# The second feed-forward layer by blocks of the hidden width in f16 halves, all masks on GpSimd, and the first weights in two loads

### What is the reference?

```python
xn = layernorm(x)
q, k, v = rope(xn @ wq.T + bq), rope(xn @ wk.T + bk), xn @ wv.T + bv      # per head
attn = softmax(where(causal, q @ k.T / sqrt(8), -inf))                   # 1e-8 is added to the sum
s = (attn @ v) @ w_out.T + b_out
quantise = lambda W: clip(round(W / (mean(abs(W)) + 1e-5)), -1, 1)
h = relu(xn @ quantise(W1).T + b1)
g = silu(h @ quantise(W2).T + b2)
y = x + s * g
```

### What does the change do?

The second layer goes by blocks of the hidden width: step 16 + f multiplies block f for all four token tiles, in its high and then its low f16 half, with all of the quantised second weights in f16. For that, ScalarE and GpSimd make the halves of all four blocks, and each step waits for the halves of its own block. Units 22 and 23 are masked by GpSimd like the others. The first pack is loaded in two parts, 260 columns with the query weights and then 256 columns with the key weights. One warm matmul before the first projection and one at step 10 are gone.

```diff
-MASKED_BY_PE = 22
-HALVED = 2
-HIGH_H_STEPS = (10, 11)
+HIGH_H_STEPS = (10, 11, 14, 15)
+LOW_H_AFTER = (3, 4, 7, 8)
-WARM_BESIDE_FIRST = {0: 1, 3: 1, 10: 1}
+WARM_BESIDE_FIRST = {0: 1, 3: 1}
...
-            sp.dma_start(packs[0][:], pack0_in).then_inc(pack_loaded[0], 16)
+            queries = 2 * D + 4
+            sp.dma_start(packs[0][:, 0:queries], pack0_in[:, 0:queries]).then_inc(pack_loaded[0], 16)
+            sp.dma_start(packs[0][:, queries:queries + 2 * D], pack0_in[:, queries:queries + 2 * D]).then_inc(keys_loaded, 16)
...
                 if side == 0:
                     pe.wait_ge(xnT_ready, 1)
                     pe.wait_ge(pack_loaded[0], 16)
+                else:
+                    pe.wait_ge(keys_loaded, 16)
...
-                if masked:
-                    mm = nc.tensor.matmul(keys_bank(unit)..., mask_bf[:, :], ident_bf..., start=False, stop=True)
...
-                if unit < MASKED_BY_PE:
-                    pe.wait_ge(causal_ready, unit + 1)
-                else:
-                    pe.wait_ge(exp_ready, unit + 1)
+                pe.wait_ge(causal_ready, unit + 1)
...
-                tokens = slice(P * t, P * (t + 1))
-                for f in range(HALVED):
-                    for part in (hT_hi, hT_lo):
-                        nc.tensor.matmul(tail[:, tokens], part[:, f, tokens], w2q[:, P * f:P * (f + 1)], start=False, stop=False)
-                for f in range(HALVED, FB):
-                    mm = nc.tensor.matmul(tail[:, tokens], hT[:, f, tokens], w2q_wide[:, P * (f - HALVED):P * (f - HALVED + 1)],
-                                          start=False, stop=t == NT - 1 and f == FB - 1)
+                pe.wait_ge(h_hi_by_act, f + 1)
+                pe.wait_ge(h_lo_ready, f + 1)
+                for part in (hT_hi, hT_lo):
+                    for t in range(NT):
+                        tokens = slice(P * t, P * (t + 1))
+                        mm = nc.tensor.matmul(tail[:, tokens], part[:, f, tokens], w2q[:, P * f:P * (f + 1)], start=False,
+                                              stop=f == FB - 1 and part is hT_lo and t == NT - 1)
...
-            keep_warm(3, spare)
+            keep_warm(2, spare)
             project_first(0)
             project_first(1)
...
-                parts = ((w1q, slice(0, F)),) if n == 0 else ((w2q, slice(0, F // 2)), (w2q_wide, slice(F // 2, F)))
-                for q, part in parts:
-                    nc.vector.scalar_tensor_tensor(q[:, :], size[:, n, part], thr[:, n:n + 1], sign[:, n, part],
-                                                   ALU.is_gt, ALU.mult).then_inc(weights_ready, 1)
+                nc.vector.scalar_tensor_tensor((w1q, w2q)[n][:, :], size[:, n, :], thr[:, n:n + 1], sign[:, n, :],
+                                               ALU.is_gt, ALU.mult).then_inc(weights_ready, 1)
...
-            for unit in range(MASKED_BY_PE):
+            for unit in range(LAST):
                 causal(unit)
-                if 3 <= unit < 3 + HALVED:
-                    low_h(unit - 3)
+                if unit in LOW_H_AFTER:
+                    low_h(LOW_H_AFTER.index(unit))
```

More of the change, by code:

```diff
@@ L65, in widths @@
     return (
-        dict(wqk=4 * D, bqk=4),
+        dict(wq=2 * D, bqk=4, wk=2 * D),
         dict(w1=F),
@@ L102, in attention_ffn_gate @@
         first, quant1, quant2, late = [named(tile, c) for tile, c in zip(packs, columns)]
-        wqk, bqk = first["wqk"].rearrange("p (w d) -> p w d", d=D), first["bqk"]
+        wqk = [first[n][:, D * k:D * (k + 1)] for n in ("wq", "wk") for k in range(2)]
+        bqk = first["bqk"]
         w1, w2 = quant1["w1"], quant2["w2"]
@@ L161, in attention_ffn_gate @@
         w1q = sb("w1q", [P, F], F16)
-        w2q = sb("w2q", [P, F // 2], F16)
-        w2q_wide = sb("w2q_wide", [P, F // 2])
+        w2q = sb("w2q", [P, F], F16)
         hT = sb("hT", [P, FB, TOK])
-        hT_hi = sb("hT_hi", [P, HALVED, TOK], F16)
-        hT_lo = sb("hT_lo", [P, HALVED, TOK], F16)
+        hT_hi = sb("hT_hi", [P, FB, TOK], F16)
+        hT_lo = sb("hT_lo", [P, FB, TOK], F16)
         th = sb("th", [P, TOK])
@@ L179, in attention_ffn_gate @@
         pack_loaded = [sem(f"pack_loaded{n}") for n in range(PACKS)]
+        keys_loaded = sem("keys_loaded")
         stored = sem("stored")
@@ L338, in project_first @@
                     pe.wait_ge(pack_loaded[0], 16)
+                else:
+                    pe.wait_ge(keys_loaded, 16)
                 for swapped in range(2):
                     mm = nc.tensor.matmul(first_bank[:, side, S * swapped:S * (swapped + 1)],
-                                          wqk[:, 2 * side + swapped, :], xnT[:, 0, :], start=True, stop=True)
+                                          wqk[2 * side + swapped], xnT[:, 0, :], start=True, stop=True)
                 mm.then_inc(qk_ps, 1)
@@ L349, in project_second @@
                     pe.wait_ge(biased_by_act, piece - 1)
-                nc.tensor.matmul(pv[:, piece % 2, 0:S], wqk[:, piece, :], xnT[:, 1, :], start=True, stop=True
+                nc.tensor.matmul(pv[:, piece % 2, 0:S], wqk[piece], xnT[:, 1, :], start=True, stop=True
                                  ).then_inc(qk_ps, 1)
@@ L434, in second_pass @@
                 queries = slice(S - wide, S)
-                masked = unit >= MASKED_BY_PE
                 for i in range(heads):
@@ L438, in second_pass @@
                     mm = nc.tensor.matmul(keys_bank(unit)[:, wide * i:wide * (i + 1)], k[:, g, keys], q[:, g, queries],
-                                          start=i == 0 or not masked, stop=not masked)
-                if masked:
-                    mm = nc.tensor.matmul(keys_bank(unit).rearrange("p (h q) -> p h q", h=heads)[:, :, 0:P], mask_bf[:, :],
-                                          ident_bf[:, :].unsqueeze(1).broadcast_to([P, heads, P]), start=False, stop=True)
+                                          start=True, stop=True)
                 mm.then_inc(second_ps, 1)
@@ L558, in hidden, with feed_forward @@
                 mm.then_inc(h_ps, 1)
-            def feed_forward(t):
-                if t == 0:
-                    pe.wait_ge(weights_ready, 3)
+            def feed_forward(f):
+                if f == 0:
+                    pe.wait_ge(weights_ready, 2)
                     pe.wait_ge(v_ready, 1)
-                    pe.wait_ge(h_by_act, FB)
                     pe.wait_ge(ones_bf_made, 1)
                     pe.wait_ge(bias_ready, 3)
-                    pe.wait_ge(h_lo_ready, HALVED)
                     nc.tensor.matmul(tail[:, :], ones_bf[:, :], bias_parts[:, 0:1, :].broadcast_to([P, NT, D]),
                                      start=True, stop=False)
-                tokens = slice(P * t, P * (t + 1))
-                for f in range(HALVED):
-                    for part in (hT_hi, hT_lo):
-                        nc.tensor.matmul(tail[:, tokens], part[:, f, tokens], w2q[:, P * f:P * (f + 1)], start=False, stop=False)
-                for f in range(HALVED, FB):
-                    mm = nc.tensor.matmul(tail[:, tokens], hT[:, f, tokens], w2q_wide[:, P * (f - HALVED):P * (f - HALVED + 1)],
-                                          start=False, stop=t == NT - 1 and f == FB - 1)
+                pe.wait_ge(h_hi_by_act, f + 1)
[5 more added lines that the diff above has]
+                                              stop=f == FB - 1 and part is hT_lo and t == NT - 1)
                 mm.then_inc(z_ps, 1)
@@ L1021, in _ @@
                 if step == GATE_STEP + 1:
-                    act.wait_ge(z_ps, NT)
+                    act.wait_ge(z_ps, FB)
                     nc.scalar.activation(th[:, :], tail[:, :], ACT.Tanh, scale=0.5).then_inc(tanh_ready, 1)
@@ L1195 @@
     parts = dict(
-        wqk=np.concatenate([w.T for w in (wq, wq[exchanged], wk, wk[exchanged])], axis=1),
+        wq=np.concatenate([wq.T, wq[exchanged].T], axis=1), wk=np.concatenate([wk.T, wk[exchanged].T], axis=1),
         bqk=np.stack([bq, bq[exchanged], bk, bk[exchanged]], axis=1),
```

### Where does the old version spend its time?

How to read it: one execution, slowest core, us unless ns; L and a number is a source line. 1 busy time by engine, 2 the same in 40 slices (tenths; PEclk the granted TensorE clock), 3 DMA queues, 4 the chain that set the end, 5 groups by cost and what they waited for, 6 DMA issues and landing times.

```text
span 57.5 us, 1217 instructions; the slowest of 8 cores (56.2 to 57.5 us)
## 1 busy us (share of the span) xinstructions
PE 50.6 (88%) x438; PEld 30.5 (53%) x438; DVE 41.2 (72%) x94; ACT 35.9 (62%) x68; POOL 33.5 (58%) x72
## 2 busy tenths in 40 slices
PE   1999969879997998999999999999989999994910
PEld 0332456456341454687665578987725766651500
DVE  2859706964999969999969963967898785466240
ACT  0920791969987599779999633776794786600500
POOL 5895999709899971298698934223366258000030
PEclk9999999999999999999999999999999999999955
DMA  0696962710049100000393000000000000012003
GB/s 0 164 97 134 225 216 84 231 61 0 0 107 221 37 0 6 11 0 6 78 218 74 0 0 11 0 0 0 0 0 0 0 11 0 0 32 60 0 0 91
DMA packets 2556, 3.13 MB, mean 54 GB/s; under 512 B 349, under 2 KB 1526, under 8 KB 2550
## 3 DMA queue, kind: packets, MB, share of 16 engines
q1 hardware_dynamic: 2370, 2.96, 22.1%
q10 hardware_dynamic: 180, 0.10, 0.7%
HBM read 1.74 MB, written 0.26 MB: 35 GB/s over the span
## 4 chain that ended last, share of the span: by engine, by line
PE 65%; DVE 13%; DMA 10%; issue 3%; ACT 2%; SPq 2%; DVEq 0%
PE scores_q L385 10%; DMA pack<-pack_in 10%; PE pv L463 10%; PE scores_k L438 9%; PE scores_q L386 7%; PE tail L576 3%; DVE mneg L774 2%; PE scores_q L340 2%; PE scores_k L556 2%; PE tail L574 2%; PE tail L542 2%; SPq L285 2%; DVE turn_a L723 2%; PE scores_q L535 2%; PE pv L359 2%
## 5 line engine op out<-in xcount | busy, mean ns | idle before, releaser
L774 DVE TENSOR_REDUCE mneg<-scores_q 128x2 f32<-128x512 f32 (+1 forms) x24 | 16.2, 686 | 2.8 <-PE scores_q L386 2.3
L1139 POOL TENSOR_SCALAR_AFFINE_SELECT probs<-probs 128x256 f32<-128x256 f32 (+1 forms) x22 | 10.9, 499 | 9.3 <-ACT probs L980 8.7
L980 ACT ACTIVATE probs<-scores_k 128x512 f32<-128x512 f32 x22 | 12.6, 598 | 5.6 <-PE scores_k L438 4.9
L438 PE MATMUL scores_k<-placed 128*128 128x256 f16 (+1 forms) x58 | 8.1, 247 | 0.3 <-ACT probs L980 0.2
L386 PE MATMUL scores_q<-mask_bf,ident_bf 128*128 128x256 bf16 (+1 forms) x24 | 7.5, 312 | 0.0
L324 PE MATMUL pv<-warm 128*128 128x512 bf16 x13 | 5.8, 583 | 1.3 <-DVE warm L694 1.3
L463 PE MATMUL pv<-probs,vaug 128*32 128x256 f32 (+1 forms) x112 | 6.1, 332 | 0.0
L438 PEld LDWEIGHTS scores_k<-placed 128*128 128x128 f16 x58 | 4.6, 98 | 2.3 <-issue 0.9
L385 PE MATMUL scores_q<-qk_stack,placed 128*128 128x256 f16 (+1 forms) x40 | 5.8, 247 | 0.0
L463 PEld LDWEIGHTS pv<-probs,vaug 128*32 128x32 f32 x112 | 3.1, 109 | 2.4 <-POOL probs L1139 0.8
L1054 POOL MEMSET placed<- 128x512 f32 x8 | 3.9, 537 | 0.7 <-DVE xn L713 0.7
(11 more groups left out here) (160 smaller groups left out, 113.0 us busy)
## 6 DMA issues: line engine op xcount, KB each, us to landing
placed<-qk_stack SPq DMA_DIRECT2D x8, 128.0 KB, 2.4
pack<-pack_in SPq DMA_DIRECT2D x2, 256.0 KB, 4.9
placed<-pattern_in SPq DMA_DIRECT2D x4, 128.0 KB, 2.7
pack<-pack_in SPq DMA_DIRECT2D x1, 258.0 KB, 5.8
xs<-x SPq DMA_DIRECT2D x2, 128.0 KB, 2.9
pack<-pack_in SPq DMA_DIRECT2D x1, 131.0 KB, 3.8
y<-res SPq DMA_DIRECT2D x1, 128.0 KB, 1.9
y<-res SPq DMA_DIRECT2D x1, 64.0 KB, 1.6
```

What stands on the lines that cost most here:

```text
L438: mm = nc.tensor.matmul(keys_bank(unit)[:, wide * i:wide * (i + 1)], k[:, g, keys], q[:, g, queries], start=i == 0 or not masked, stop=not ...
L774: nc.vector.tensor_reduce(dst, src, axis=AX_X, op=ALU.max, negate=True).then_inc(max_ready, 1)
L980: nc.scalar.activation(probs[:, n, u // 3, KINDS[u % 3], :], keys_bank(unit), ACT.Exp, scale=SCALE).then_inc(exp_ready, 1)
L1139: nc.gpsimd.affine_select(out=view, in_=view, pattern=[[0, heads], [1, P]], compare_op=ALU.is_ge, fill=0.0, base=0, channel_multiplier=-1) ...
```

### What were the times without the change?

| | before |
|---|---|
| median of 3 runs | 58.67 us (58.59 to 58.85) |
| the profiled execution's own time | 59.21 us |
| its span on the slowest core | 57.5 us (all cores 56.2 to 57.5) |
| busy, share of the span | TensorE 88%, VectorE 72%, ScalarE 62%, GpSimd 58% |
| the chain that ended last | TensorE 65%, VectorE 13%, DMA 10%, issue 3%, ScalarE 2% |
| granted TensorE clock, mean by core | 0.975 to 0.997 |

### What was expected?

From 12.8 us the chain was taken to run almost wholly through TensorE. Savings 1.1 + 0.2 + 0.4 + 0.1 = 1.8 us, less a little for exponentials, gave 1.65 us less: 57.0 us, between 56.2 and 57.9 us.

### Did it help?

Run time went down by 1.5%.

The changed kernel takes 57.85 us (57.73 to 57.98, four runs) where the kernel before takes 58.76 us in the same comparison: a ratio of 0.9846 with a 95% interval of 0.9812 to 0.9879, 0.91 us less. The forecast was 57.0 us, so a little over half of the gain came. The profiled execution took 57.85 us, with a span of 56.1 us.

What follows compares the result with a forecast made beforehand.

Steps and rivals of the forecast that it cites:

- the second layer: Steps 16 to 19: eight f16 matmuls at 0.44 us replace 0.22 plus 0.50 us, saving 0.28 us per step, 1.1 us.
- a warm matmul: Step 10: the warm matmul stood on the chain with 0.22 us; its removal saves 0.2 us.
- an earlier start: First projection: query half lands earlier, so TensorE and VectorE start at most 0.8 us sooner; counted as 0.4 us.
- the mask matmuls: Last two units: 0.11 and about 0.22 us of matmuls go, but output projection needs VectorE's copy; about 0.1 us.
- the two more pairs of halves fall into idle time of ScalarE and GpSimd: Second layer: making the added f16 halves was taken to fit idle time, with no cost in the sum.
- ScalarE's exponentials in steps 21 and 22: Steps 21 and 22, where TensorE already waits for them: a little of the 1.8 us given back, leaving 1.65 us.
- the forecast's way to a slower kernel: Near the start: clock falls from 2.4 to 1.2 GHz, key half lands no sooner; 59.2 us; slower had chance 0.05.

### Why the kernel became faster by half of what was forecast

The forecast was 57.0 us, from 1.1 us for the second layer, 0.2 us for a warm matmul, 0.4 us for an earlier start and 0.1 us for the mask matmuls, less a little. The time went from 58.76 to 57.85 us, just inside the stated range of 56.2 to 57.9 us. That it lies inside is in part luck: the largest term was right, but two waits that stood at nothing in the sum took 0.47 us of it, and of the other 0.7 us of terms only about 0.2 us came. The main cause of the gain is the second layer in f16 halves: put in alone, with one load, the warm matmuls and TensorE's masks kept, it shortens the stretch from VectorE's first rotation to its last residual add from 46.10 to 45.48 us, exactly as much as the whole change does. The load in two parts gives about 0.2 us more, outside that stretch.

The size of that term, 0.28 us in each of four steps, was right. Eight f16 matmuls take 0.45 us where four f16 and two f32 ones took 0.72 us, and 1.1 us of shorter matmuls did reach the end of the stretch once nothing ate them: with two waits taken away it takes 45.00 us, 1.10 us less than before.

The step that failed there is "the two more pairs of halves fall into idle time of ScalarE and GpSimd". GpSimd was idle, but it was not alone. Its new subtraction of 1.16 us runs beside the small VectorE instruction that splits the maxima for the next head group. That instruction takes 0.63 us instead of 0.17 us, ends 0.03 us behind the subtraction, and TensorE's transposes wait for it. With the subtraction cut to 16 columns the instruction takes 0.17 us again and the stretch is 0.21 us shorter. The price could have been read from the kernel before: there the same small instruction of the first head group took 0.45 us beside a GpSimd subtraction of 0.67 us, ended 0.03 us behind it, and stood on the chain that ended last.

The second hidden cost was not in the sum at all. All second weights in f16 made one VectorE instruction of 0.74 us out of two, of which the first took 0.48 us. GpSimd's mask of unit 5, which starts just after it, takes 1.17 us instead of 0.90 us (0.64 us alone), and the second weighting on TensorE starts 0.28 us later. With two instructions again the stretch is 0.26 us shorter, though VectorE takes 0.5 us longer for them.

Both look like one behaviour from two sides: in each of these places a VectorE and a GpSimd instruction overlapped, and the later one made no headway until the earlier one was done. The mask ended 0.49 and 0.50 us after the quantising instruction ahead of it, whether that took 0.48 or 0.74 us, and the small instruction ended 0.03 us behind the subtraction. The Trainium skill states such a wait in "SBUF — State Buffer", section "Who interferes with whom": the two engines share a pair of ports, a VectorE instruction with two inputs in SBUF contends with a GpSimd instruction that reads SBUF, and of one in a two-port mode it says that whoever issues first has the pair for its whole instruction and "the other **fully blocks** (not throttle)". The trace agrees in both places, by the numbers above; which mode the small instruction ran in, no row shows. The page also says that `tensor_reduce` never contends on this chip. Here the maximum, which began 0.17 us ahead of the same subtraction and overlapped it, kept its 0.69 us, and the subtraction took its usual 1.16 us.

The warm matmul of step 10 gave nothing instead of 0.2 us. It stood on the chain that ended last, but without it TensorE reached step 11 early and waited 0.26 us for VectorE's maxima, which ran from 25.80 us for 1.29 us before and from 25.81 us for 1.28 us now.

The mask matmuls gave nothing instead of 0.1 us. The output projection behind them waits for VectorE's copy; it started 39.92 us after the first rotation before (47.96 less 8.04) and 39.30 us after it now (47.35 less 8.05), the same 0.62 us earlier that the stretch was already. GpSimd's two added masks were done at 48.76 us on core 1, 0.40 us before TensorE's next sums. That the second layer alone gives the whole 0.62 us shows both terms to be nothing.

The earlier start was mis-sized at 0.4 us; it gave about 0.2 us. The projection's wait for the load was read from the slowest core, whose first rotation began at 9.02 us, and only three of the eight cores had that load on their chain. The mean core's first rotation began at 8.14 us, and at 7.95 us with the change. With the load in one piece again it began at 8.11 us, the time was 58.04 us, and a core's span in mean over four executions was 56.00 us instead of 55.76 us. The two times lie within each other's scatter; the 0.2 us rest on the spans.

ScalarE's exponentials in steps 21 and 22, to which the forecast gave back a little, took nothing: with both waits gone the whole 1.1 us came through. Without the two warm matmuls the granted clock stayed at its upper level, 2.4 GHz, until the last two of 40 slices, so the fall to 1.2 GHz near the start, the forecast's way to a slower kernel, did not come about.

### What carries over to other kernels?

Before work is put into idle time of GpSimd or VectorE, look at what the other of the two runs in the same microsecond: a long instruction with nobody waiting for it can hold up a short one on the critical path, and cutting it in two can help although it costs more busy time. A piece on the chain is worth only the distance to the next-latest wait, so look at what else the instruction behind it waits for. A row of the slowest core can show that core's bad luck: compare the other cores before a wait at the start goes into a sum.

### What did the runs show of the hardware?

A VectorE instruction on 128 x 16 elements, 0.17 us alone, took 0.63 us beside a GpSimd subtraction of 1.16 us, and a GpSimd mask on 128 x 512, 0.64 us alone, took 0.90 or 1.17 us behind a VectorE instruction of 0.48 or 0.74 us. That so small an instruction waits for the end of so long a one was not expected; the kernel before shows it too, with 0.45 us beside a subtraction of 0.67 us.

Between the same two instructions, cores and executions agree far better than the times do: 45.47 to 45.50 us over the eight cores of the changed kernel, where the spans of the same execution run from 55.5 to 56.1 us. In three of the other runs one or two cores lay 0.1 to 0.3 us above the rest, those with the lowest mean granted clock of their execution (0.965 to 0.972). For differences of a quarter of a microsecond that stretch is the better measure.
